# Attention softmax statistics: maximum and inverse sums spread over the partitions by two f32r matmuls each, transposes six matmuls earlier, inverses computed inside the next chunk

**Profile.** How to read it: one execution, slowest core, us unless ns; L and a number is a source line. 1 busy time by engine, 2 the same in 40 slices (tenths; PEclk the granted TensorE clock), 3 DMA queues, 4 the chain that set the end, 5 groups by cost and what they waited for, 6 DMA issues and landing times.

```text
span 3019.9 us, 47042 instructions
## 1 busy us (share of the span) xinstructions
PE 2769.8 (92%) x12817; PEld 2335.6 (77%) x12817; DVE 2276.2 (75%) x3383; ACT 1687.6 (56%) x3086; POOL 1462.7 (48%) x1000
## 2 busy tenths in 40 slices
PE   7996488888888699999999999999999999999997
PEld 3885355555555589998888998989999888999996
DVE  3417699999999658777767778775877776677777
ACT  4314245545545256666656666665666665666665
POOL 3000499999998014544433444551444443344445
PEclk9998688988888699999999999999999999999999
DMA  6000312222221411111142111123111114100000
GB/s 190 0 0 0 76 46 80 68 64 75 73 66 55 149 40 62 61 43 55 62 136 75 45 43 55 61 86 110 62 61 43 55 61 131 41 26 24 24 24 18
DMA packets 121033, 184.72 MB, mean 61 GB/s; under 512 B 22514, under 2 KB 110898, under 8 KB 120882
## 3 DMA queue, kind: packets, MB, share of 16 engines
q1 hardware_dynamic: 120914, 183.37, 19.4%
HBM read 111.57 MB, written 51.38 MB: 54 GB/s over the span
## 4 chain that ended last, share of the span: by engine, by line
PE 73%; issue 12%; DVE 10%; POOL 1%; ACT 1%; DMA 1%; SPq 1%; DVEq 1%; POOLq 0%; ACTq 0%
PE ps L1327 72%; DVE buf L1135 5%; DVE p_lo L1208 1%; POOL buf L731 1%; DVE p_f L1275 1%; DMA xq_lo<-lo_spill 1%; SPq L483 0%; PE ps L1552 0%; DVEq L1124 0%; ACT y_raw L814 0%; DVE path_w L279 0%; DMA x_ring<-in_x 0%; PE ps L1413 0%; DVE y_hi L974 0%; DVE y_lo L1070 0%
## 5 line engine op out<-in xcount | busy, mean ns | idle before, releaser
L758 POOL TENSOR_TENSOR p_sum<-p_f,p_sum 128x448 f32<-128x448 f32 (+1 forms) x644 | 761.9, 1183 | 677.0 <-DVE p_lo L1208 674.7
L1327 PE MATMUL ps<-staged,path_w 98*128 98x448 f32 x1792 | 555.3, 449 | 138.0 <-DVE buf L1135 95.9
L1135 DVE SCALAR_TENSOR_TENSOR buf<-ps,buf 128x896 f32<-128x896 f32 x625 | 631.6, 1086 | 22.4 <-issue 10.4
L1201 DVE TENSOR_TENSOR row_max<-ps,row_max 128x448 f32<-128x448 f32 (+1 forms) x644 | 399.6, 620 | 313.8 <-ACT scores L898 313.5
L1327 PEld LDWEIGHTS ps<-staged,path_w 98*128 98x128 f32 x1792 | 365.3, 226 | 327.8 <-DVE buf L1135 260.2
L925 ACT ACTIVATE p_hi<-p_f 128x448 fp32r<-128x448 f32 (+1 forms) x700 | 405.1, 579 | 334.1 <-PE ps L1327 329.6
L1208 DVE TENSOR_TENSOR p_lo<-p_f,p_hi 128x448 fp32r<-128x448 f32 (+1 forms) x700 | 542.8, 776 | 2.7 <-ACT p_hi L925 0.9
L1327 PE MATMUL ps<-p_hi,v_hi 128*128 128x448 f32 (+1 forms) x1400 | 524.1, 374 | 18.3 <-DVE p_lo L1208 17.5
L731 POOL TENSOR_TENSOR buf<-buf,buf 128x896 f32<-128x896 f32 x243 | 513.5, 2113 | 48.6 <-ACT buf L852 29.1
L1327 PE MATMUL ps<-xq_hi,t_hi 128*128 (+3 forms) x1400 | 529.2, 378 | 0.9 <-DVE v_lo L1173 0.9
L1327 PE MATMUL ps<-p_hi,v_lo 128*128 128x448 f32 (+1 forms) x1400 | 513.7, 367 | 0.0
(11 more groups left out here) (177 smaller groups left out, 2754.0 us busy)
## 6 DMA issues: line engine op xcount, KB each, us to landing
xq_hi<-hi_spill SPq DMA_DIRECT2D x43, 448.0 KB, 4.0
xq_lo<-lo_spill SPq DMA_DIRECT2D x43, 448.0 KB, 4.6
x_ring<-in_x SPq DMA_DIRECT2D x28, 448.0 KB, 4.4
staged<-y_hi SPq DMA_DIRECT2D x224, 56.0 KB, 2.0
x_again<-in_x SPq DMA_DIRECT2D x28, 448.0 KB, 3.5
s_spill<-buf SPq DMA_DIRECT2D x28, 448.0 KB, 3.2
x_res<-s_spill SPq DMA_DIRECT2D x28, 448.0 KB, 4.2
out<-o_buf SPq DMA_DIRECT2D x28, 448.0 KB, 2.9
```

The costliest lines, as they stand in the source:

```text
L758: pool.tensor_tensor(p_sum[0:m, :], p_f[0:m, i % FRING], (p_f[0:m, 0] if i == 1 else p_sum[0:m, :]), ALU.add)\
L1135: dve.scalar_tensor_tensor(acc, ps[:, s:s + 2, 0:CHUNK], 0.0, acc if i or like else x_again[0][:, :, :], ALU.max, ALU.add).then_inc(dve_re ...
L1201: dve.tensor_tensor(row_max[0:m, :], ps[0:m, i % SRING, 0:CHUNK], scores[0:m, 0] if i == 1 else row_max[0:m, :], ALU.max)\
L1327: return nc.tensor.matmul(out, lhsT, rhs, start=start, stop=stop)
```

**Timings so far.**

| what | value |
|---|---|
| time, median of 3 runs | 3018.52 us (3015.82 to 3021.6) |
| the profiled execution: its own time, its span | 3021.66 us, 3019.9 us |
| PE busy | 2769.8 us, 92% |
| PE weight load busy | 2335.6 us, 77% |
| DVE busy | 2276.2 us, 75% |
| ACT busy | 1687.6 us, 56% |
| POOL busy | 1462.7 us, 48% |
| chain that ended last | PE 73%, issue 12%, DVE 10% |

**Reference program.**

```python
def _L1_conv_ref(x, Wq, Wk, Wv, gamma):
    B, C, H, W = x.shape          # 4, 256, 56, 56
    N = H * W                     # 3136
    xt = x.reshape(B, C, N)
    q = jnp.einsum('oc,bcn->bon', Wq, xt)
    k = jnp.einsum('oc,bcn->bon', Wk, xt)
    v = jnp.einsum('oc,bcn->bon', Wv, xt)
    energy = jnp.einsum('bon,bom->bnm', q, k)
    attn = jax.nn.softmax(energy, axis=-1)
    out = jnp.einsum('bcm,bnm->bcn', v, attn).reshape(B, C, H, W)
    return gamma * out + x
```

**Modification.** The diagonals of the maxima and of the inverses become f32r, as a high and a low half in one shared buffer, so that each spread is two accumulating f32r matmuls in place of one f32 matmul. For it DVE rounds the 112x4 numbers, subtracts, and writes two diagonals of 112x448 instead of one. The transposes of the running maximum are issued ahead of the last but one value tile instead of the last one (of the loop's 28 steps, in step 26 rather than 27). The inverses of chunk g are computed by DVE in step 5 of the next stage rather than at the end of chunk g's own; the spread moves from step 4 to 8, the scaling from 8 to 11, the residual from 12 to 14, and its normalisation from 20 to 22. After an image's last stage the inverses come at the start of the next image's first scores.

```diff
-AT_SPREAD, AT_SCALE, AT_ADD, AT_RESIDUAL = 4, 8, 12, 20
+AT_INVERT, AT_SPREAD, AT_SCALE, AT_ADD, AT_RESIDUAL = 5, 8, 11, 14, 22
+AT_TURN = NMT + 1
...
-            def spread(values, out):
+            def spread(values, half):
                 return dve.tensor_tensor(
-                    out[:, :, :],
+                    diag[:, half],
                     ident[0:QSUB, 0:QSUB].unsqueeze(1).to_broadcast([QSUB, 4, QSUB]),
                     values[:, :].unsqueeze(2).to_broadcast([QSUB, 4, QSUB]), ALU.mult)
...
-                dve.wait_ge(maxq_done, g + 1)
-                spread(max_q, diag).then_inc(diag_done, 1)
+                dve.wait_ge(maxq_done, 3 * g + 1)
+                copy(max_hi[:, :], max_q[:, :]).then_inc(maxq_done, 1)
+                dve.wait_ge(maxq_done, 3 * g + 2)
+                dve.tensor_tensor(max_lo[:, :], max_q[:, :], max_hi[:, :].bitcast(F32),
+                                  ALU.subtract).then_inc(maxq_done, 1)
+                spread(max_hi.bitcast(F32), 0).then_inc(diag_done, 1)
+                dve.wait_ge(maxq_done, 3 * g + 3)
+                spread(max_lo, 1).then_inc(diag_done, 1)
...
-                dve.wait_ge(inv_step, 2 * g + 2)
-                spread(inv_q, inv_diag).then_inc(inv_diag_done, 1)
+                dve.wait_ge(inv_step, 4 * g + 2)
+                copy(inv_hi[:, :], inv_q[:, :]).then_inc(inv_step, 1)
+                dve.wait_ge(inv_step, 4 * g + 3)
+                dve.tensor_tensor(inv_lo[:, :], inv_q[:, :], inv_hi[:, :].bitcast(F32),
+                                  ALU.subtract).then_inc(inv_step, 1)
+                spread(inv_hi.bitcast(F32), 0).then_inc(inv_diag_done, 1)
+                dve.wait_ge(inv_step, 4 * g + 4)
+                spread(inv_lo, 1).then_inc(inv_diag_done, 1)
...
+                    if late and i == AT_INVERT:
+                        inverses(g - 1)
                     if late and i == AT_SCALE:
                         scale_out(g - 1)
...
                 if ahead:
                     maxima(g + 1)
-                inverses(g)
...
             def scores_of(n, before):
+                if before is not None:
+                    inverses(n - 1)
...
             def spread_max(g):
-                pe.wait_ge(diag_done, g + 1)
-                mm(ps[:, BANK_MAX, 0:CHUNK], ones[0:QSUB, :],
-                   diag[:, :, :].rearrange("p a n -> p (a n)")).then_inc(maxb_done, 1)
+                for half in range(2):
+                    pe.wait_ge(diag_done, 2 * g + half + 1)
+                    ins = mm(ps[:, BANK_MAX, 0:CHUNK], ones_r[:, :],
+                             diag[:, half].rearrange("p a n -> p (a n)"),
+                             start=half == 0, stop=half == 1)
+                ins.then_inc(maxb_done, 1)
...
-                    if ahead and i == NMT + LAG - 1:
+                    if ahead and i == AT_TURN:
                         turn_max(g + 1)
```

More of the change, by code:

```diff
@@ L253, in conv_attention_kernel @@
     o_buf = place("o_buf", [PART, HALVES, CHUNK])
-    diag = place("diag", [QSUB, 4, QSUB])
-    inv_diag = place("inv_diag", [QSUB, 4, QSUB])
+    diag = place("diag", [QSUB, 2, 4, QSUB], F32R)
+    ones_r = place("ones_r", [QSUB, PART], F32R)
     max_q = place("max_q", [QSUB, 4])
+    max_hi = place("max_hi", [QSUB, 4], F32R)
+    max_lo = place("max_lo", [QSUB, 4])
     inv_q = place("inv_q", [QSUB, 4])
+    inv_hi = place("inv_hi", [QSUB, 4], F32R)
+    inv_lo = place("inv_lo", [QSUB, 4])
     l1_end = cursor[0]
@@ L414, in conv_attention_kernel @@
     max_turned = sem("max_turned")
+    ones_rounded = sem("ones_rounded")
     maxq_done = sem("maxq_done")
@@ L1192, in _ @@
             lows(len(PIECES) - 1, at)
+            copy(ones_r[:, :], ones[0:QSUB, :]).then_inc(ones_rounded, 1)
             def running_max(n, i):
@@ L1230, in inverses @@
                 dve.reciprocal(inv_q[:, :], ps[0:QSUB, BANK_SUM, 0:4]).then_inc(inv_step, 1)
-                dve.wait_ge(inv_step, 2 * g + 1)
+                dve.wait_ge(inv_step, 4 * g + 1)
                 dve.tensor_scalar(inv_q[:, :], inv_q[:, :], c1("gamma")[0:QSUB], None,
                                   ALU.mult).then_inc(inv_step, 1)
-                dve.wait_ge(inv_step, 2 * g + 2)
-                spread(inv_q, inv_diag).then_inc(inv_diag_done, 1)
+                dve.wait_ge(inv_step, 4 * g + 2)
[6 more added lines that the diff above has]
+                spread(inv_lo, 1).then_inc(inv_diag_done, 1)
             def scale_out(g):
@@ L1320, in _ @@
             batch(BATCH - 1, False)
+            inverses(NALL - 1)
             scale_out(NALL - 1)
@@ L1572, in spread_inverses @@
             def spread_inverses(g):
-                pe.wait_ge(inv_diag_done, g + 1)
-                mm(ps[:, BANK_SUM, 0:CHUNK], ones[0:QSUB, :],
-                   inv_diag[:, :, :].rearrange("p a n -> p (a n)")).then_inc(inv_spread, 1)
+                for half in range(2):
+                    pe.wait_ge(inv_diag_done, 2 * g + half + 1)
+                    ins = mm(ps[:, BANK_SUM, 0:CHUNK], ones_r[:, :],
+                             diag[:, half].rearrange("p a n -> p (a n)"),
+                             start=half == 0, stop=half == 1)
+                ins.then_inc(inv_spread, 1)
             def stage(b, j, ahead, late, following):
@@ L1582, in stage @@
                         qk(b, j + 1, i)
-                    if following and not ahead and i % 2 == 0:
+                    if following and not ahead and i % 2 == 0 and i // 2 < T_UNITS:
                         t_of(b, i // 2)
-                    if ahead and i == NMT + LAG - 1:
+                    if ahead and i == AT_TURN:
                         turn_max(g + 1)
@@ L1617, in batch @@
                 stage(b, NCH - 1, False, True, following)
+            pe.wait_ge(ones_rounded, 1)
             scores_of(0, None)
```

**Predicted.** The prediction took TensorE as the bound in a steady chunk: 23 us back from the spreads, 5 us lost at uncovered maxima and the last end, so minus 18 us. It gave 3000 us, 2991 to 3010 in 8 of 10 cases.

**Effect.** The edit cost 0.72% of the run time.

The changed kernel takes 3040.47 us (median of 4 runs, 3037.4 to 3045.75) against 3020.06 us before: the ratio is 1.0072, 95% interval 1.0051 to 1.0094, so it is slower by 20 us. The profiled execution took 3045.75 us, with a span of 3044.0 us against 3019.9.

The account below looks back on a forecast made before the run.

Parts of the forecast that it names:

- The inverses at step 5 fall where VectorE has slack: Next stage's step 5: VectorE was to take in the inverses, 2.1 us of its time, where it has slack.
- strongest way to a slower kernel: Step 5 without slack: inverses hold up TensorE 2.1 us in 24 chunks, 50 us against 23, near 3050 us; slower: 0.06.
- Each spread gives back 0.41 us: Spreads of maxima and inverses: two f32r matmuls take 0.42 us against about 0.83; 23 us over 28 of each.
- Both halves of the maximum are there half a microsecond early: Chunk's end: transposes come 1.25 us earlier, VectorE's work grows 1.1 us, so both halves are about half a microsecond early.
- Image ends even, 4 us for the maxima without cover, 1 us at the end: Image ends count zero; maxima behind each image's first scores lose about 1 us, four times; last image's end about 1 us.
- The 1 to 1.5 us that moving the inverses was to give back: Last stage of the first three images: 1 to 1.5 us back each, set against the inverses' 2.1 us; counted zero.

**Why the prediction missed.**

The prediction was 3000 us, 18 us faster; the kernel became 20 us slower. The forecast put 20 us of gain into the 24 intervals between chunks of one image and 2 us of loss elsewhere. In the profiled executions these intervals gave 4 us, and the image ends, the kernel's start and its end lost 28 us. Two steps failed: the one that counted the image ends as even, and the one that gave VectorE slack for the moved inverses.

**Main cause of the slower kernel: the residual add two steps later.** The forecast priced the inverses' move and passed over POOL's add going from step 12 to 14 of a chunk's stage, which it thus put at nothing. In an image's last stage SyncE issues, in this order, the store behind the add, the next residual load, and the query loads for the next image's projections. A later add is a later query load. TensorE then stood 5.1 us for it in the first image, where before it stood 0.6, and the first 8 us behind the stand ran at a granted clock of 0.82, the products 0.37 us apart and not 0.2: part of them at 1.2 GHz, the lower of the two levels. Of what the two steps cost there, about 3.5 us are the later load and 1.5 us the lower clock: the 18 products behind the stand took 5.2 us instead of 3.7. This happened in three images. It is shown from both sides: the kernel before with the add alone in step 14 takes 3030.8 us against 3016.9 us beside it (ratio 1.0057, 1.0041 to 1.0074), 14 us more; the changed kernel with the add alone back in step 12 takes 3025.3 us (ratio 1.0031 instead of 1.0072), and its three image ends are 18.5 us shorter together.

What counts is the add's place in the stage, not its time. In the kernel before with the add alone late, it starts 34.7 us behind the last transposes of the first image; in the changed kernel with the add back in step 12, it starts at 34.4 us, hardly earlier. Yet TensorE stood 5.2 us in the one and 0.7 us in the other, since it came to the projection 39.3 us behind the transposes in the one and 43.5 us in the other. In the kernel before the add starts at 31.2 us and TensorE comes at 40.2 us. The inverses' half of the change thus delays TensorE as well as the load; the two steps delay the load alone.

**"The inverses at step 5 fall where VectorE has slack": wrong, and with it the gain in the steady chunks.** The forecast took the evidence from steps 8 and 9, where VectorE makes the scaling and a split "without stopping TensorE". Even that was not so: in 15 of the 24 intervals of the kernel before, two of TensorE's starts, behind this split, are 0.40 us apart instead of 0.20. At step 5 VectorE has just come out of its wait for POOL's first sum, and TensorE needs the low half of key tile 4 soon after. The work was also longer than the 2.1 us said: 2.8 us (1313.20 to 1316.01 in one chunk), since the 112x4 product with gamma took 1.21 us beside POOL's sum, where 0.23 us was forecast. TensorE stood 0.5 us in 7 and 0.76 us in 13 of the 20 steady chunks, so the chain through VectorE held them at 64.0 us, and what the two spreads gave back, 0.52 us, was waited away (with the 0.2 us at the split, which are gone, this is about the 0.67 us that TensorE stood on average). The forecast's strongest way to a slower kernel, step 5 without slack, had thus found the right place, but its price of 2.1 us a chunk was three times too high. Shown: with the add in step 12, the inverses in step 7 instead of 5 (their spread in 9 instead of 8) bring the median steady chunk from 64.0 to 63.4 us and the kernel from 3025.3 to 3013.3 us (ratio to the kernel before 1.0031 and 0.9987, the latter 0.9974 to 1.0000).

**"Each spread gives back 0.41 us": the sum missed.** Two f32r matmuls cost 0.41 us at the inverses, as said, but the f32 spread there had cost 0.75 us and not the 0.83 us read at the maximum, so 0.34 us came back. At the maximum 0.83 - 0.65 = 0.18 us came back. Here the first of the pair is followed after 0.29 us and not 0.20, in chunks where its diagonals were ready as in those where they were not; why is open. Some 0.13 us more go with the late second diagonal: with the maximum's half of the change alone, a chunk in which it was ready as the pair started had a spread of 0.52 us.

**"Both halves of the maximum are there half a microsecond early": wrong.** The second diagonal was done 0.15 us after the first spread matmul began. It had been 0.41 us early, and the transposes came 1.24 us earlier as said, but the way from the transposes to the last diagonal grew by 1.8 us where 1.1 was forecast: the first diagonal took 1.59 us instead of 0.62, while POOL's last sums ran. With the maximum's half of the change alone another operation of the same chain lasted 1 us longer than elsewhere while POOL's last sum ran (the rounding of the 112x4 numbers, 1.15 us instead of 0.17), and the second diagonal was as late.

**"Image ends even, 4 us for the maxima without cover, 1 us at the end": too little.** With the add back in step 12 the three image ends stay 6.6 us above before. With the inverses undone as well they are 3.4 us above, which is the maximum's part, about as forecast; the other 3.3 us belong to the inverses' half of the change, counted as zero (what of it is the move itself and what the later steps behind it was not tried apart). The 1 to 1.5 us that moving the inverses was to give back at the start of an image's last stage did not come: TensorE's first stand there went from 1.84 to 1.67 us, and a second of 1.6 us stands behind the inverses at their new place. From the last transposes to the end 3.3 us were lost.

That a 0.23 us instruction took 1.21 us fits what the Trainium skill says under "SBUF — State Buffer", section "SBUF: two separate sides": VectorE and GpSimd share a port pair as an "exclusive lock". By that rule a VectorE instruction with two SBUF inputs or in a two-port mode and a GpSimd instruction that reads SBUF do not share it: whichever starts first keeps it for the whole instruction, and the other waits. The trace agrees for the 112x4 product in length and end: 1.21 us, ended at 1314.62 with GpSimd's sum at 1314.59, and 0.23 us where no sum ran. Which of the two was first it does not settle, as the starts are 0.03 us apart (1313.41 and 1313.44).

**What to carry to other kernels.**

An operation moved by two steps in a loop body is moved in every stage that shares the body, also in the last one, where the pace and the waits are others: follow each moved instruction to the queue that waits for it, and price the latest transfer behind it. Work put into "idle" time of an engine must be placed against the next thing that the bound engine takes from it, at that very step; slack a few steps later says nothing. When a cheaper matmul stream leaves the chunk at the same time to 0.1 us, look for a stand that is longer where the rest is shorter: another engine's chain sets the time.

**What the runs showed of the hardware.**

- A 112x4 product of VectorE, 0.23 us alone, took 1.21 us beside a GpSimd sum of 1.15 us, and ended with it. Over the 28 chunks this instruction took 28.5 us, against 6.4 us before.
- After a stand of 5.1 us the granted clock of TensorE was 0.82 over the next 8 us, with products 0.37 us apart at first (0.61 and 0.74 behind stands of 5.3 us in the next two images); the stand of 0.64 us before left it at 1.00.
- Inside a chunk the f32 spread of 112x448 cost TensorE 0.75 us and two accumulating f32r matmuls for it 0.41 us; at a chunk's end the one cost 0.83 us and the other 0.52 to 0.65 us.
- At a granted clock of 1.00 the products start 0.2067 us apart in some stretches and 0.2027 us in others, 2% less. In 7 of the 20 steady chunks of the changed kernel the wider spacing ran on from the spread of the maximum to the stand 19 us behind the transposes, in the other 13 it ended at the chunk's end. What starts or ends it was not tried.
